# Cross attention on one core: another order of products in the units with an output tile, an inverse root of four operations, and the context loaded first

**Trace summary.** One profiled execution on the slowest core, in us unless ns is written; L12 is line 12 of the kernel. 1 busy time (PEld: TensorE's weight loads), 2 busy tenths in 40 slices (PEclk: granted clock), 3 DMA queues, 4 the chain that ended last, 5 costly groups with the idle time before them and its releaser, 6 DMA issues.

```text
span 245.3 us, 4161 instructions
## 1 busy us (share of the span) xinstructions
PE 236.4 (96%) x1319; PEld 108.6 (44%) x1319; DVE 204.4 (83%) x345; ACT 178.8 (73%) x351; POOL 49.8 (20%) x111
## 2 busy tenths in 40 slices
PE   8699999999998999999999999999999999999985
PEld 3348474463543444434344443444434344333344
DVE  4899798997759999999999998999899899960243
ACT  2276756257277889898898887988989898879630
POOL 2000000011020201206114236430706403062000
PEclk9999999999999999999999999999999999999999
DMA  5978799483560418336244364624527360033104
GB/s 173 359 138 333 201 293 359 164 267 121 201 189 5 131 59 219 94 117 185 82 130 119 100 190 108 170 74 130 157 71 193 112 160 25 9 88 132 44 0 171
DMA packets 26219, 36.02 MB, mean 147 GB/s; under 512 B 4390, under 2 KB 12838, under 8 KB 26198
## 3 DMA queue, kind: packets, MB, share of 16 engines
q1 hardware_dynamic: 26198, 35.77, 48.9%
HBM read 21.53 MB, written 13.73 MB: 144 GB/s over the span
## 4 chain that ended last, share of the span: by engine, by line
PE 88%; DVE 6%; ACT 3%; DMA 1%; issue 1%; ACTq 0%; DVEq 0%
PE ps L876 25%; PE ps L834 19%; PE ps L861 18%; PE ps L804 10%; PE ps L813 5%; PE ps L893 5%; PE ps L794 3%; ACT probs L609 2%; PE ps L896 1%; DVE neg_max L671 1%; DMA xin<-x 1%; PE ps L847 1%; DVE neg_max L685 1%; DVE xn L655 1%; DVE parts L663 1%
## 5 line engine op out<-in xcount | busy, mean ns | idle before, releaser
L609 ACT ACTIVATE probs<-ps 128x512 f32<-128x512 f32 x256 | 134.9, 605 | 21.5 <-PE ps L861 19.8
L685 DVE TENSOR_REDUCE neg_max<-ps 128x1 f32<-128x512 f32 (+1 forms) x161 | 134.5, 892 | 9.3 <-PE ps L834 7.2
L834 PE MATMUL ps<-ks,qs 48*128 48x512 f32 x256 | 76.4, 454 | 1.1 <-DVE neg_max L685 1.0
L861 PE MATMUL ps<-qs,ks 51*128 51x512 f32 x256 | 70.7, 436 | 0.4 <-ACT probs L609 0.3
L876 PE MATMUL ps<-probs,v_st 128*32 128x512 f32 x512 | 68.2, 604 | 1.1 <-ACT probs L609 0.9
L834 PEld LDWEIGHTS ps<-ks,qs 48*128 48x128 f32 x256 | 33.1, 184 | 48.0 <-ACT probs L609 18.8
L861 PEld LDWEIGHTS ps<-qs,ks 51*128 51x128 f32 x256 | 36.4, 184 | 22.9 <-ACT probs L609 12.4
L461 POOL TENSOR_TENSOR m_parts<-neg_max,zeros 128x16 bf16<-128x16 f32 x16 | 3.5, 221 | 158.7 <-DVE neg_max L685 84.3
L671 DVE TENSOR_REDUCE neg_max<-ps 128x2 f32<-128x1024 f32 x16 | 19.3, 1218 | 4.7 <-PE ps L834 4.7
L538 ACT ACTIVATE lnT<-ps,lnc 128x512 f32<-128x512 f32 x24 | 16.9, 775 | 6.9 <-PE ps L794 6.9
L876 PEld LDWEIGHTS ps<-probs,v_st 128*32 128x32 f32 x512 | 10.2, 107 | 22.3 <-issue 18.6
(11 more groups left out here) (55 smaller groups left out, 145.2 us busy)
## 6 DMA issues: line engine op xcount, KB each, us to landing
q_rows<-parts SPq DMA_DIRECT2D x8, 512.0 KB, 3.0
k_rows<-parts SPq DMA_DIRECT2D x8, 512.0 KB, 3.0
qs<-q_rows SPq DMA_DIRECT2D x32, 128.0 KB, 2.8
ks<-k_rows SPq DMA_DIRECT2D x32, 128.0 KB, 2.9
unit_out<-o_sb SPq DMA_DIRECT2D x12, 256.0 KB, 2.7
cin<-context SPq DMA_DIRECT2D x4, 512.0 KB, 6.3
qs<-q_rows SPq DMA_DIRECT2D x32, 64.0 KB, 2.7
ks<-k_rows SPq DMA_DIRECT2D x32, 64.0 KB, 2.9
```

The source lines that it names most:

```text
L609: nc.scalar.activation(probs[:, q % 4, m % G, :], bank[score_bank(m)], ACT.Exp, scale=SCALE)\
L685: nc.vector.tensor_reduce(dst, src, AX.X, ALU.max, negate=True).then_inc(s_red, 1)
L834: r = nc.tensor.matmul(bank[max_bank(n)], qs[own, g, c, bass.ts(t, P)], ks[own, g, c, :], start=True, stop=True)
L861: nc.tensor.matmul(bank[score_bank(m)], ks[own, g, j // 2, bass.ts(t, P)], qs[own, g, j // 2, :], start=True, stop=True).then_inc(s_st, 1)
```

**Starting point.**

- median of 3 runs: 247.48 us (247.47 to 248.45)
- profiled execution, own time: 247.11 us
- its span in the profile: 245.3 us
- TensorE (PE) busy: 236.4 us, 96%
- VectorE (DVE) busy: 204.4 us, 83%
- ScalarE (ACT) busy: 178.8 us, 73%
- GpSimd (POOL) busy: 49.8 us, 20%
- granted TensorE clock: full in all 40 slices

**Reference program.**

```python
qh = _split_heads(layer_norm(q, ln_q_g, ln_q_b) @ w_q.T)
kh = _split_heads(layer_norm(k, ln_k_g, ln_k_b) @ w_k.T)
vh = _split_heads(layer_norm(v, ln_v_g, ln_v_b) @ w_v.T)
scores = jnp.einsum('bhqp,bhkp->bhqk', qh, kh) / jnp.sqrt(jnp.float32(P_S))
attn = jax.nn.softmax(scores, axis=-1)
ctx = jnp.einsum('bhqk,bhkp->bhqp', attn, vh)
ctx = ctx.transpose(0, 2, 1, 3).reshape(b, q_l, H_S)
out = ctx @ w_fc.T + b_fc
return q + out
```

**Modification.** Four things. Units with an output tile get other banks, another order of scores (S) and maxima (M), twelve groups of reductions instead of eleven, and their transpose of maxima directly behind a value product; the copy of their output tile comes one exponential later. The inverse root is the reciprocal of (y/4 + v/y), with y = 2 sqrt(v + eps) from ScalarE and v/y taken from the variance plus eps: four VectorE operations instead of five. The first context is loaded ahead of wq. A projection waits for each transposed half by itself, and the first query projection is split: one of its four products stands ahead of the context's transposes.

```diff
-              (0, 2, 6, 4, 5, 6, 0, 6, 2, 6, 2, 5, 4, 5, 0, 1))
+              (6, 2, 1, 2, 6, 1, 3, 2, 5, 0, 5, 4, 6, 5, 4, 6))
 MAX_BANK = (...
-            (5, 4, 3, 0, 1, 2, 4, 5, 1, 3, 4, 0, 1, 2, 3, 6))
+            (4, 5, 0, 3, 5, 4, 6, 1, 4, 1, 2, 3, 0, 2, 1, 3))
 MAX_GROUP = (...
-             ((0, 2), (2, 1), (3, 1), (4, 2), (6, 1), (7, 1), (8, 1), (9, 2), (11, 2), (13, 2), (15, 1)))
-ROWS_BANK = (4, 6, 5)
+             ((0, 2), (2, 1), (3, 1), (4, 2), (6, 1), (7, 1), (8, 1), (9, 2), (11, 1), (12, 1), (13, 2), (15, 1)))
+ROWS_BANK = (4, 6, 6)
-FC_BANK = 3
+FC_BANK = 0
-LAST_BANK = (0, 1, 4, 6)
+LAST_BANK = (0, 1, 4, 5)
-        "MMSSMSMSMMSSFSMMSSMMMTMSSSMMMMSSSS")
+        "MMSMSSMSSMMSFMSMSSMTSMMMSSSMMSSMSM")
...
+            sp.dma_start(cin[:, 0:T], c_t[0]).then_inc(s_lc[0], DMA)
             sp.dma_start(w_sb["q"][:, :, :], wq.rearrange("(f p) n -> p f n", p=P)).then_inc(s_wq, DMA)
-            sp.dma_start(cin[:, 0:T], c_t[0]).then_inc(s_lc[0], DMA)
...
                     nc.scalar.activation(std[:, bass.ts(n, T)], mv[:, bass.ts(n, T), 1], ACT.Sqrt,
-                                         bias=eps[:, 0:1]).then_inc(s_sd, 1)
+                                         scale=4.0, bias=eps[:, 0:1]).then_inc(s_sd, 1)
...
-                if FIRST_OUT <= u < WOVEN and m % TILES == 6:
+                if FIRST_OUT <= u < WOVEN and m % TILES == 7:
                     woven_output(u - FIRST_OUT)
...
             def inverse_std(own, done):
-                y, y2, vy2, corr = (newton[:, k, own] for k in range(4))
-                nc.vector.reciprocal(y, std[:, own]).then_inc(s_nw, 1)
+                half, quotient, mean_root = (newton[:, k, own] for k in range(3))
+                nc.vector.reciprocal(half, std[:, own]).then_inc(s_nw, 1)
                 dve.wait_ge(s_nw, done + 1)
-                nc.vector.tensor_tensor(y2, y, y, ALU.mult).then_inc(s_nw, 1)
+                nc.vector.scalar_tensor_tensor(out=quotient, in0=mv[:, own, 1], scalar=EPS, in1=half,
+                                               op0=ALU.add, op1=ALU.mult).then_inc(s_nw, 1)
                 dve.wait_ge(s_nw, done + 2)
-                nc.vector.scalar_tensor_tensor(out=vy2, in0=mv[:, own, 1], scalar=EPS, in1=y2,
-                                               op0=ALU.add, op1=ALU.mult).then_inc(s_nw, 1)
+                nc.vector.scalar_tensor_tensor(out=mean_root, in0=std[:, own], scalar=0.25, in1=quotient,
+                                               op0=ALU.mult, op1=ALU.add).then_inc(s_nw, 1)
                 dve.wait_ge(s_nw, done + 3)
-                nc.vector.tensor_scalar(corr, vy2, -0.5, 1.5, ALU.mult, ALU.add).then_inc(s_nw, 1)
+                nc.vector.reciprocal(rstd[:, own], mean_root).then_inc(s_nw, 1)
                 dve.wait_ge(s_nw, done + 4)
-                nc.vector.tensor_tensor(rstd[:, own], y, corr, ALU.mult).then_inc(s_nw, 1)
-                dve.wait_ge(s_nw, done + 5)
...
-            def projection(b, n, half):
-
-                pe.wait_ge(s_tev, 6 * b + 2 * n + 2)
-                wait_first(pe, ("qk"[n], b, half))
-                for f in range(FT):
+            def projection(b, n, half, own=(0, 1)):
+
+                if own[0] == 0:
+                    wait_first(pe, ("qk"[n], b, half))
+                for f in own:
+                    pe.wait_ge(s_tev, 6 * b + 2 * n + f + 1)
                     r = nc.tensor.matmul(bank[BANK["qk"[n], b, half]], w_sb["qk"[n]][:, f, bass.ts(half, P)],
                                          lnT[:, n, f, :], start=(f == 0), stop=(f == FT - 1))
-                r.then_inc(s_prj, 1)
+                if own[-1] == FT - 1:
+                    r.then_inc(s_prj, 1)
...
             projection(0, 0, 0)
+            projection(0, 0, 1, (0,))
             transposes(0, 1)
-            projection(0, 0, 1)
+            projection(0, 0, 1, (1,))
```

More of the change, by code:

```diff
@@ L44 @@
               (2, 6, 3, 2, 6, 0, 6, 0, 5, 1, 5, 6, 4, 2, 5, 6),
-              (0, 2, 6, 4, 5, 6, 0, 6, 2, 6, 2, 5, 4, 5, 0, 1))
+              (6, 2, 1, 2, 6, 1, 3, 2, 5, 0, 5, 4, 6, 5, 4, 6))
 MAX_BANK = ((5, 1, 0, 6, 5, 0, 1, 2, 5, 0, 1, 2, 6, 5, 1, 4),
             (5, 0, 1, 4, 5, 2, 1, 4, 3, 2, 0, 3, 1, 0, 3, 4),
-            (5, 4, 3, 0, 1, 2, 4, 5, 1, 3, 4, 0, 1, 2, 3, 6))
+            (4, 5, 0, 3, 5, 4, 6, 1, 4, 1, 2, 3, 0, 2, 1, 3))
 MAX_PLACE = ((0, 8, 1, 9, 2, 3, 10, 11, 12, 4, 13, 5, 14, 6, 15, 7),
              (0, 8, 9, 1, 2, 4, 3, 11, 10, 5, 12, 13, 14, 6, 7, 15),
-             (8, 0, 9, 1, 2, 10, 11, 3, 12, 4, 13, 5, 6, 7, 14, 15))
+             (0, 8, 9, 1, 10, 2, 11, 3, 12, 4, 5, 13, 6, 14, 7, 15))
 MAX_GROUP = (((0, 1), (1, 2), (3, 2), (5, 2), (7, 1), (8, 1), (9, 2), (11, 1), (12, 2), (14, 1), (15, 1)),
              ((0, 1), (1, 2), (3, 1), (4, 1), (5, 2), (7, 2), (9, 1), (10, 1), (11, 1), (12, 2), (14, 1), (15, 1)),
-             ((0, 2), (2, 1), (3, 1), (4, 2), (6, 1), (7, 1), (8, 1), (9, 2), (11, 2), (13, 2), (15, 1)))
-ROWS_BANK = (4, 6, 5)
+             ((0, 2), (2, 1), (3, 1), (4, 2), (6, 1), (7, 1), (8, 1), (9, 2), (11, 1), (12, 1), (13, 2), (15, 1)))
+ROWS_BANK = (4, 6, 6)
 ROWS_AT = (8, 9, 9, 8)
@@ L58 @@
 WOVEN_OUTS = WOVEN - FIRST_OUT
-FC_BANK = 3
+FC_BANK = 0
 AFTER = {WOVEN * T: WOVEN_OUTS, WOVEN * T + 4: WOVEN_OUTS + 1, WOVEN * T + 6: WOVEN_OUTS + 2}
-LAST_BANK = (0, 1, 4, 6)
+LAST_BANK = (0, 1, 4, 5)
 OUT_BANK = (2, 3)
-TAIL_BANK = (0, 1, 5, 4, 6, 2, 3)
+TAIL_BANK = (0, 1, 6, 4, 5, 2, 3)
 UNIT = ("SSSMSSSMMMSMSTMMSMSSMMMSSSMMMSMMS",
         "MMSSSMSMSMSMMMMSSSTMSMSSSMMMSSSMM",
-        "MMSSMSMSMMSSFSMMSSMMMTMSSSMMMMSSSS")
+        "MMSMSSMSSMMSFMSMSSMTSMMMSSSMMSSMSM")
 FIRST = [("x", 0), ("q", 0), ("c", 0), ("k", 0), ("v", 0), ("x", 1), ("c", 1), ("q", 1)]
@@ L161 @@
 DMA = 16
-NEWTON = 5 * (B + 1)
+NEWTON = 4 * (B + 1)
 def build(nc, x, ctx_in, wq, wk, wv, wfc, wfc_last, ln_cols, b_fc, eye, out):
@@ L689, in recip @@
                 nc.vector.reciprocal(recips[:, b, :], sums[:, b, :]).then_inc(s_rc, 1)
-            nc.vector.memset(eps[:, :], EPS).then_inc(s_eps, 1)
+            nc.vector.memset(eps[:, :], 4 * EPS).then_inc(s_eps, 1)
             nc.vector.memset(heat[:, :], 0.0).then_inc(s_heat, 1)
@@ L696, in _ @@
                 dve.wait_ge(s_sd, n + 1)
-                inverse_std(bass.ts(n, T), 5 * n)
+                inverse_std(bass.ts(n, T), 4 * n)
                 normalise(0, n)
@@ L706, in _ @@
                 dve.wait_ge(s_sd, 2 * i + 4)
-                inverse_std(slice(0, 2 * T), 5 * i + 10)
+                inverse_std(slice(0, 2 * T), 4 * i + 8)
                 normalise(i + 1, 0)
@@ L718, in _ @@
             dve.wait_ge(s_sd, 2 * 2 + 4)
-            inverse_std(slice(0, 2 * T), 5 * 2 + 10)
+            inverse_std(slice(0, 2 * T), 4 * 2 + 8)
             normalise(3, 0)
@@ L1010, in unit_with_output @@
                 score(0)
+                maximum(2)
                 score(1)
-                maximum(2)
                 score(2)
@@ L1016, in unit_with_output @@
                 score(3)
+                score(4)
                 maximum(4)
                 maximum(5)
-                score(4)
                 score(5)
                 output_tile(u - FIRST_OUT)
+                maximum(6)
                 score(6)
-                maximum(6)
                 maximum(7)
@@ L1028, in unit_with_output @@
                 values_product(T * u)
+                max_transpose(u + 1, mt_ps[rows_bank(u + 1)])
+                score(9)
                 maximum(9)
                 maximum(10)
-                max_transpose(u + 1, mt_ps[rows_bank(u + 1)])
                 maximum(11)
-                score(9)
                 score(10)
                 score(11)
+                score(12)
+                values_product(T * u + 1)
                 maximum(12)
-                values_product(T * u + 1)
                 maximum(13)
-                maximum(14)
-                maximum(15)
-                score(12)
                 score(13)
                 score(14)
+                maximum(14)
                 score(15)
+                maximum(15)
                 values_product(T * u + 2)
```

**Predicted.** The prediction took TensorE to bound almost everything, with idle time only at the kernel's head and the output units' two edges. It summed -1.2 + 0.2 - 0.4 = -1.4 us, of 247.48: 246.1 us, 8 times in 10 between 245.4 and 247.2.

**After the run.** Change in run time: -0.88%.

The changed kernel took 245.58 us (median of 6 runs, 245.42 to 245.82) against 247.57 us for the kernel before on the same chip; the ratio is 0.9912, 95% interval 0.9897 to 0.9928. The profiled execution's span is 243.8 us; it was 245.3.

What follows compares the result with a forecast made beforehand.

Steps and rivals of the forecast that it cites:

- the head: Start of the kernel: shorter inverse roots and an earlier first projection bring projection k forward, about 1.2 us saved.
- Reordering inside such a unit can remove nothing there.: Inside units with an output tile: TensorE is busy for all of its time, 10.50 of 10.50 us, so no gain.
- Most of the 1.2 us should last: After the kernel's start: TensorE is busy from projection k on, so most of the 1.2 us gained there stays.
- the first edge: Entry into the output units: one product fewer runs ahead of the wait for maxima in bank 4, 0.2 us more stall.
- the last edge: Exit from the output units: the next score no longer waits for the last four scores' exponentials, about 0.4 us less.
- the way to end on the other side: Twelfth group and bank distances stall TensorE 0.3 us in each of six output units, transfers eat the start's gain: 248.0 us.

**Why the forecast was right in direction and wrong about the place.**

The forecast was 246.1 us, 1.4 us less than before, in a range of 245.4 to 247.2. The time was 245.58 us, 2.0 us less than the 247.57 beside it. That the sum came out near was luck: it left out a gain inside the six units with an output tile and counted a gain in the head that was in good part lost again, and the two errors partly cancelled.

**The main cause** is the place of the transpose of maxima in the six units with an output tile. The products for scores and maxima contract over only 48 or 51 rows, and are called half-height products here; a value product is the product of probabilities and values. In the old order the transpose stood inside a run of seven half-height products and split it into two and five; in the new order it stands ahead of all seven, directly behind a value product. The stretch with the transpose took 1.49 us before and takes 1.29: 0.2 us in each of six units, 1.2 us in all. Moved alone in the old kernel, the transpose saved 0.75 us (246.82 against 247.57). Put back alone in the changed kernel, two products later, it cost 1.6 us (247.14 against 245.58), of which the profiled executions put 1.24 down to the split run and 0.35 to a wait that this edit adds, for ScalarE's copy of the output tile out of the bank that the next score writes (other runs gave 0.1 back).

**Wrong: "Reordering inside such a unit can remove nothing there."** This is the step that failed: the sum put the inside of the six units at nothing, and by the profiled executions it gave 0.91 us of 1.53. It was read from a busy time of 10.50 of 10.50 us. The changed units are as busy, and four of five are shorter: 10.32 of 10.32 us where it was 10.53 of 10.53. Busy time counts a TensorE that runs one half-height product alone, or loses time at the border between kinds of product, just as one that runs two at once. The start times would have told it: from the start of a run to the next other product, two take 0.44 us, five 0.89, six 0.91 and seven 1.13, which is 0.23 us a pair and 0.2 us a run. The trace of the kernel before alone holds all four numbers. It also shows that the transpose did not wait where it stood: two half-height products take 0.43 us in the head too, ahead of a projection. Two pages of the Trainium skill bear on this. Perfetto Trace Analysis, in its note on judging how close a kernel is to roofline, calls matmul busy time a bad metric for that, as matmuls are pipelined. TensorEngine Tiling (Array Packing), under Key Properties, says that changing the tiling mode, as opposed to the tile, drains the engine. The trace agrees with the first: 100% busy at 10.5 and at 10.3 us. It fits the second, with 0.2 us lost for each further run; that the 0.2 us is such a drain, and not something else at the border, no run here separates.

**Right, then wrong: the head.** The first projection of the context, for the keys, was forecast to start at 14.05 us, and started at 14.22 instead of 15.32: 1.1 us, by the steps named (two shorter inverse roots, an earlier first projection). Loading wq behind the context did no harm: it landed near 7.9 us, as estimated, and the first projection started at 9.68. The earlier context brought nothing that shows: it had landed at 7.8 us before, and VectorE was not free for it until 8.21. "Most of the 1.2 us should last" failed. The head's edits alone gave 0.67 us (246.90 against 247.57). The rest was lost at 40 us: ScalarE may copy the projections of batch 2 only when the rows of batch 1 have been written out of the same buffer, and it waited 1.25 and 0.66 us for that write. In the profiled execution of the kernel before this write landed 6.0 us behind its issue at 33.6, about 0.4 us before the copy at 40.03, so no wait showed, and TensorE busy without a gap hid that a second chain had hardly any slack. With batch 2 in another buffer the changed kernel took 244.47 us, 1.1 us less, and TensorE's new stall of 0.92 us at 46 us was gone. That shows where the gain went. Part of these 1.1 us the kernel before might have won by the other buffer too, as it waited 0.80 us for the same write in an execution with the transpose moved; that wasn't tried.

**Too large: the first edge** (the entry into the units with an output tile), forecast at 0.2 us more stall. The idle time ahead of one product rose from 0.39 to 0.91 us, but from the first value product of unit 7 (145.27 and 145.13 us) to the first output tile (154.40 and 154.32) it is only 0.06 us more: the product that used to run ahead of the wait now runs behind it, in a pair.

**Nearly right: the last edge** (the exit from these units), forecast at 0.4 us less and measured at 0.58 (2.45 to 1.87 us between two value products). The main reason is the one named: the next score no longer waits for the last exponentials. One reading in it was wrong: bank 0 was last used by maximum 12, not by score 9, and that is early enough as well. With the transpose put back it stayed at 1.89, so it comes from the order and the banks.

**Half right: the way to end on the other side.** It named a twelfth group of reductions and new bank distances that would cost 0.3 us in each of the six units. There is such a cost, but it is smaller. In the profiled executions the runs of seven that follow the transpose's stretch and its value product take 0.40 us more in all six units, the run of six behind the output tile takes 1.18 us instead of 1.02 and 1.04 in the second and the sixth, together 0.32 us with small differences, and other runs of six take 0.40 us less. Beside the 1.2 us of the transpose that leaves a loss of 0.3 us. In the second unit the last pair of the run of six starts at 166.45 us, just behind a reduction of VectorE at its bank; for the runs of seven no wait shows. Which of the twelfth reduction, the later copy, the banks or the halves of the maxima makes the rest was not tried apart. It also had transfers eat the head's gain. They did, but through the write of batch 1's rows and not through the loads of the stacks.

**The sum, in the profiled executions:** -0.08 us up to the first output tile (head -0.14 at the first value product of unit 7, first edge +0.06), units -0.91 (from the first output tile to the last value product of unit 13, 59.48 to 58.57 us), last edge -0.58, what follows +0.04: -1.53 us, where the spans differ by 1.56. By the medians the head gives 0.67 and the rest 1.32 (246.90 to 245.58); the head's share is larger there since the kernel before had a favourable execution in its profile.

**What to carry to other kernels.**

A stretch in which TensorE is busy for 100% of the time may still be shortened: take the starts of its products, and see what a run of each kind costs and how often the kinds change. Put a lone full-height product beside other full-height ones, so that the half-height ones stay in one run, but only where the banks are free in time: with the output tile's product moved beside a value product, whose bank was not free, this kernel took 254.48 us, 9 us more. When a chain is shortened, look for the transfers that used to land just in time: a wait of zero in the profile before is not slack.

**What the runs showed of the hardware that was not expected.**

- Half-height products (48 or 51 rows by 128 columns, 512 moving columns) start together in pairs and cost 0.23 us a pair; a run of them between other products costs about 0.2 us once, and five are as long as six (0.89 and 0.91 us).
- The write of batch 1's query rows (512 KB each) didn't land earlier for being issued earlier. In the changed kernel it was issued at 34.53 us and ScalarE was released at 40.34; with the transpose back it was issued at 33.12 and released ScalarE at 40.50. So its issue did not set it; whether the other transfers in flight did, no run separates. It moves by some 0.8 us between executions with the same head (39.66 to 40.50).
- Issuing the four key transfers of one stack, at 25 us, took 2.8 to 3.1 us in three profiled executions (the changed kernel's two and the head alone) and 1.8 us in the five others; in the changed kernel one of the four took 1.64 us instead of 0.43. The executions without that stall released the first copy no sooner (39.9 to 40.8 us against 39.7 to 40.3; left out are the kernel before, whose copy did not wait, and the one with the other buffer).
